# Own spare rows for unused expert tiles, a wait per expert for the weights, and six of eight low weight parts sent early

## The chip, the cores and the metric

The kernel runs on one core of one Trainium2 chip. The metric is device time in microseconds (us), the median of several executions. Before the change it is 1321.93 us (three runs, 1321.51 to 1325.5).

## The reference, cut to what matters

One transformer layer over 1024 tokens of width 512, in float32: a layer norm, linear attention with 32 heads of width 128, a residual, and then a mixture of 8 experts of which each token takes the two with the largest logits.

```python
x = x + _L0_attn_ref(_layernorm(x), qkv_w, out_w, gate_w, norm_w)
h = _layernorm(x)
logits = h @ W_gate + b_gate
_, top_idx = jax.lax.top_k(logits, 2)
y_all = jax.nn.relu(jnp.einsum('bsd,edh->bseh', h, W_e) + b_e)
y = jnp.take_along_axis(y_all, top_idx[..., None], axis=2)
x = x + y.mean(axis=2)
```

For the inputs used, the reference's routing gives the experts 233, 169, 115, 168, 497, 521, 146 and 199 rows, 2048 in all.

## The kernel before

The heads go through a projection and attention pipeline that is bound by TensorE (about 1140 us). Every float32 factor is split into a high and a low part, and a product is three matmuls (helper `three`, L939 to L943). While the heads run, SP also loads the experts' weights piece by piece; they are split, and the parts go back to DRAM (`pieces_at`).

Routing. Per pair of token tiles VectorE computes the choice (`choose`), TensorE the place of each token within its expert's area (`place`), and GpSimd (POOL) sends the normalised rows, 516 floats each with the token's number at column 512, to DRAM with two indirect DMAs per tile (L449, 16 in all, semaphore `scattered`). In `slots_at` each expert has an area of 1024 rows; before that, every row of it was filled with a blank row, whose token number points behind the real outputs (L319, and L332 for one more tile, `DUMMY`). `plan` (L855 to L886) then cuts the filled rows into tiles of 128 rows of one expert. The routing above needs 2, 2, 1, 2, 4, 5, 2 and 2 tiles: 20 of them, numbers 0 to 19, while the program always runs SLOT_TILES = 23. So tiles 20, 21 and 22 are unused; all three read the tile `DUMMY` and are added to the same 128 rows behind the outputs.

Expert stage, for n = 0 to 22. SP reads the tile's number from SBUF into a register and issues the row load (L364, L367; seven row buffers, so load n waits until tile n-7 has been added to the output). TensorE turns the rows (L1192), ScalarE and VectorE make the high and low part (L621, L893), TensorE multiplies (L1209), VectorE adds the bias (L902), ScalarE applies relu and halves (L629), POOL adds the result to the output in DRAM with an indirect DMA (L465). Only additions that can't meet in the same output row may be in flight together. Tiles of one expert hold different tokens; two experts may hold the same token. `after[j]` holds, for tile n, up to which count POOL has to wait on the semaphore of tile n-j-1 (three semaphores in turn, `f_added`): the full count if the expert differs, 16 less if it is the same one. For unused tiles `mine` is zero, so that they always wait for the full count.

Weights of the expert stage. When the last head's projections are done, SP sends the eight high parts to SBUF (L345, 1 MB each), after the last head's attention five low parts (LATE = 5, L351), then the eight tiles of x2 to the output (L354), and only after the last output projection three more low parts (L357) and the biases `be` (L358), because their places in SBUF are in use until then. Then it waits for `plan_ready` and for all 16 scatters (L361, L362). TensorE waits ahead of tile 0 for all 16 weight transfers (L1202, L1203).

Of the kernel before, what the change touches and what calls it, by code (L numbers as in the profile page):

```python
# [40 lines left out]
AHEAD = 7  # L41
TRI = 0
# [40 lines left out]
def layer(nc, x, weights, experts, head_consts, w_gate, b_gate, b_exp, route_consts, out):  # L83
    with ExitStack() as ctx:
        def sb(name, shape, dt=F32):
            return ctx.enter_context(nc.sbuf_tensor(name, shape, dt))

        def here():
            return (nc.sbuf_base + 31) // 32 * 32

        def over(name, shape, place, dt=F32):

            return nc.alloc_sbuf_tensor_at(name, shape, dt, offset=place)
# [4 lines left out]
        def sem(name):  # L98
            return ctx.enter_context(nc.semaphore(name))
# [10 lines left out]
        raw1 = sb("raw1", [P, HC, WCOLS])  # L110
        wh1 = sb("wh1", [P, HC, WCOLS], F32R)
        wl1 = sb("wl1", [P, HC, WCOLS], F32R)
        gh = [sb(f"gh{j}", [P, TOKENS], F32R) for j in range(2)]
        gl = [sb(f"gl{j}", [P, TOKENS], F32R) for j in range(2)]
        v = sb("v", [P, TILES, 2 * HD])
# [9 lines left out]
        kv = [sb(f"kv{j}", [P, HD]) for j in range(2)]  # L125
        sq = [sb(f"sq{j}", [P, HALF]) for j in range(2)]
# [15 lines left out]
        blank = sb("blank", [P, ROW])  # L142
        at_piece = here()
# [25 lines left out]
        mine = sb("mine", [P, SLOT_TILES])  # L169
# [7 lines left out]
        xT = [over(f"xT{j}", [P, HC, P], at_bias + 4 * EXPERTS * HID + 4 * HC * P * j) for j in range(2)]  # L177
# [15 lines left out]
        slots_at = nc.dram_tensor("slots_at", (DUMMY + 1, P, ROW), F32).ap()  # L193
# [15 lines left out]
        weh_in = sem("weh_in")  # L209
        wel_in = sem("wel_in")  # L210
# [67 lines left out]
        LATE = 5  # L278
# [14 lines left out]
        def _(sp):  # L293
# [9 lines left out]
            sp.wait_ge(blank_made, 2)  # L303
# [28 lines left out]
            sp.dma_start(slots_at[DUMMY], blank[:, :]).then_inc(blanked, 16)  # L332

# [6 lines left out]
            def whole(tensor, k, e):  # L340
                return tensor[:, e, :].bitcast(F32).rearrange("p (c h) -> p c h", c=HC), pieces_at[k][HC * e:HC * (e + 1)].rearrange("c p h -> p c h")

            sp.wait_ge(piece_sent, 32 * HEADS)
            for e in range(EXPERTS):
                sp.dma_start(*whole(weh, 0, e)).then_inc(weh_in, 16)  # L345
# [4 lines left out]
            for e in range(LATE):  # L350
                sp.dma_start(*whole(wel, 1, e)).then_inc(wel_in, 16)  # L351
# [4 lines left out]
            for e in range(LATE, EXPERTS):  # L356
                sp.dma_start(*whole(wel, 1, e)).then_inc(wel_in, 16)  # L357
# [3 lines left out]
            sp.wait_ge(plan_ready, 2)  # L361
            sp.wait_ge(scattered, 16 * TILES * TOP_K)  # L362
            for n in range(SLOT_TILES):
                at = nc.sync.value_load(slot_tile[0:1, n:n + 1], min_val=0, max_val=DUMMY)  # L364
                if n >= AHEAD:
                    sp.wait_ge(f_added[(n - AHEAD) % 3], 16 * landed(n - AHEAD))
                sp.dma_start(rows[n % AHEAD][:, :], slots_at[at]).then_inc(rows_in[n % AHEAD], 16)  # L367
# [4 lines left out]
        def _(pool):  # L372
# [8 lines left out]
            nc.gpsimd.iota(blank[:, IDC:IDC + 1].bitcast(I32), [[0, 1]], base=TOKENS,  # L381
                           channel_multiplier=1).then_inc(blank_made, 1)
# [61 lines left out]
            pool.wait_ge(blanked, 16 * (DUMMY + 1))  # L444
# [216 lines left out]
        def _(dve):  # L661
# [193 lines left out]
            def plan():  # L855
# [16 lines left out]
                link(nc.vector.tensor_scalar(mine[:, :], which[:, :], EXPERTS - 0.5, 16.0, ALU.is_lt, ALU.mult))  # L872
# [6 lines left out]
                link(nc.vector.tensor_tensor(start[:, :], which[:, :], start[:, :], ALU.subtract))  # L879
                nc.vector.tensor_scalar(slot_tile[:, :], start[:, :], float(DUMMY), None, ALU.min).then_inc(plan_ready, 1)  # L880
                for j in range(2):
                    link(nc.vector.tensor_tensor(alike[j][:, j + 1:], alike[j][:, j + 1:], mine[:, j + 1:], ALU.mult))
                    link(nc.vector.tensor_tensor(alike[j][:, j + 1:],
                                                 rc[:, AFTER + j * SLOT_TILES + j + 1:AFTER + (j + 1) * SLOT_TILES],
                                                 alike[j][:, j + 1:], ALU.subtract))
                    nc.vector.tensor_copy(after[j][:, j + 1:], alike[j][:, j + 1:]).then_inc(order_ready, 1)  # L886
# [51 lines left out]
        def _(pe):  # L938
# [257 lines left out]
            def expert_tile(n):  # L1196

                e = nc.tensor.value_load(slot_expert[0:1, n:n + 1], min_val=0, max_val=EXPERTS - 1)
                if n == 0:
                    pe.wait_ge(x2_ready, TILES)  # L1200
                    pe.wait_ge(sel_ready, GROUPS)
                    pe.wait_ge(weh_in, 16 * EXPERTS)  # L1202
                    pe.wait_ge(wel_in, 16 * EXPERTS)  # L1203
                if n >= 4:
                    pe.wait_ge(z_ready, n - 3)
                pe.wait_ge(gxl_ready, n + 1)
                for c in range(HC):
                    cols = slice(c * HID, (c + 1) * HID)
                    last = three(ps_out[n % 4][:, :], (gxh[n % 2][:, c, :], gxl[n % 2][:, c, :]),  # L1209
                                 (weh[:, e, cols], wel[:, e, cols]), c == 0, c == HC - 1)  # L1210
                last.then_inc(f_done, 1)
# [145 lines left out]
```

## Time and profile before

| what | us |
|---|---|
| median of the runs | 1321.93 |
| the profiled execution's own time | 1322.88 |
| its span, first to last instruction | 1321.1 |
| first matmul of the head pipeline | 17.73 |
| last indirect DMA of the routing issued | 1202.22 |
| first row load of the expert stage issued | 1212.21 |
| first matmul on expert weights | 1217.87 |
| addition of tile 19 issued | 1294.58 |
| addition of tile 22 issued | 1312.12 |

Times are counted from the span's start. PE is TensorE, ACT ScalarE, DVE VectorE, POOL GpSimd, SP the engine that issues most DMAs; a "q" behind a name is its sequencer. The clock column gives TensorE's granted clock, 1.00 for full speed.

### The profile page before, as it was taken

Reading aid. Unit: us, or ns where it says so; the run is one execution under the profiler, and the core shown is the slowest. Engines: PE = TensorE matmul, PEld = TensorE weight load, DVE = VectorE, ACT = ScalarE, POOL = GpSimd, SP = SyncE. Lnnn points to the kernel's source line nnn. Section 1 sums busy time; section 2 is a strip of 40 time slices with the busy share of each in tenths; the row PEclk is TensorE's granted clock in tenths of the full one; section 3 lists DMA queues with packets and bytes.
Section 4 is the critical chain, followed back from the end, with each engine's and each line's share of the span. In section 5 each row is a group of like instructions: output and inputs, shape, how many; then the busy total and the mean of one; then the engine's idle time right before and its main releaser. Section 6 shows DMA issues by size and latency. Waiting matters only on the chain.

```text
span 1321.1 us, 21975 instructions
## 1 busy us (share of the span) xinstructions
PE 1248.4 (94%) x7356; PEld 1088.9 (82%) x7356; DVE 511.2 (39%) x1078; ACT 458.8 (35%) x954; POOL 292.1 (22%) x225
## 2 busy tenths in 40 slices
PE   5999999999999999999999999999999999973983
PEld 4898888888898988888888889898988888763762
DVE  6233334343434343333334342434343333582431
ACT  4343333334343333333333333333333333340331
POOL 3222112212212222112112212212222121133352
PEclk9999999999999999999999999999999999985997
DMA  6222222212222222222221112222222222698683
GB/s 225 84 85 84 85 84 65 65 59 78 84 84 84 84 84 81 70 84 84 84 84 61 60 65 81 84 84 84 84 84 76 76 84 84 221 320 304 105 161 48
DMA packets 52061, 131.40 MB, mean 99 GB/s; under 512 B 5504, under 2 KB 9728, under 8 KB 47552
## 3 DMA queue, kind: packets, MB, share of 16 engines
q1 hardware_dynamic: 47328, 120.51, 27.7%
q0 software_dynamic: 4704, 10.52, 4.3%
q8 instruction: 16, 0.26, 0.1%
q14 instruction: 13, 0.11, 0.0%
HBM read 84.44 MB, written 46.57 MB: 99 GB/s over the span
## 4 chain that ended last, share of the span: by engine, by line
PE 89%; DMA 4%; DVE 3%; issue 2%; ACT 1%; POOLq 0%; SPq 0%; POOL 0%; DVEq 0%; ACTq 0%
PE ps_proj L941 14%; PE ps_proj L943 14%; PE ps_proj L942 14%; PE ps_vo L941 9%; PE ps_vo L943 9%; PE ps_vo L942 9%; PE ps_o L1010 4%; PE ps_s L968 4%; PE ps_o L1015 4%; PE ps_kv L1005 4%; PE ps_t L966 2%; DMA out<-relu,rows 2%; DMA out<-sq,rows 1%; DMA xs<-x 1%; DVE stats L680 1%
## 5 line engine op out<-in xcount | busy, mean ns | idle before, releaser
L941 PE MATMUL ps_proj<-xl,wh 128*128 128x512 f32 x768 | 324.6, 423 | 1.9 <-DVE xl L697 1.9
L943 PE MATMUL ps_proj<-xh,wl 128*128 128x512 f32 x768 | 303.1, 395 | 0.0
L942 PE MATMUL ps_proj<-xh,wh 128*128 128x512 f32 x768 | 300.5, 391 | 0.0
L520 ACT ACTIVATE kn<-ps_t,cst 128x128 f32<-128x128 f32 x254 | 93.2, 367 | 501.7 <-PE ps_t L966 495.0
L739 DVE TENSOR_TENSOR pm<-ps_s,cst 128x128 f32<-128x128 f32 x254 | 74.0, 292 | 355.2 <-PE ps_s L968 354.7
L419 POOL TENSOR_TENSOR qdT<-qT,cst 128x512 f32<-128x512 f32 x64 | 97.7, 1527 | 396.2 <-ACT qT L552 208.1
L943 PEld LDWEIGHTS ps_proj<-xh,wl 128*128 128x128 f32 x768 | 144.6, 188 | 33.7
L941 PEld LDWEIGHTS ps_proj<-xl,wh 128*128 128x128 f32 x768 | 145.8, 190 | 24.0 <-DVE xl L697 2.8
L942 PEld LDWEIGHTS ps_proj<-xh,wh 128*128 128x128 f32 x768 | 146.0, 190 | 22.6
L407 POOL TENSOR_TENSOR sqacc<-sqacc,sq 128x512 f32<-128x512 f32 x64 | 82.8, 1294 | 366.1 <-ACT sq L505 366.1
L941 PE MATMUL ps_vo<-wl,xh 128*128 128x256 f32 x512 | 154.7, 302 | 0.0
L757 DVE SCALAR_TENSOR_TENSOR kv<-kv,cst,ps_kv 128x128 f32<-128x128 f32 x192 | 66.7, 347 | 222.2 <-PE ps_kv L1005 220.5
L943 PE MATMUL ps_vo<-wh,xl 128*128 128x256 f32 x512 | 145.0, 283 | 0.0
L942 PE MATMUL ps_vo<-wh,xh 128*128 128x256 f32 x512 | 144.6, 283 | 0.0
L702 DVE TENSOR_TENSOR wl<-raw,wh 128x640 fp32r<-128x640 f32 x128 | 122.6, 957 | 13.2 <-ACT wh L494 13.2
L941 PE MATMUL ps_vo<-wl,gh 128*128 128x512 f32 x246 | 107.8, 438 | 0.0
L942 PEld LDWEIGHTS ps_vo<-wh,xh 128*128 128x128 f32 x512 | 97.8, 191 | 0.4
L941 PEld LDWEIGHTS ps_vo<-wl,xh 128*128 128x128 f32 x512 | 97.7, 191 | 0.4
L943 PEld LDWEIGHTS ps_vo<-wh,xl 128*128 128x128 f32 x512 | 97.4, 190 | 0.0
L943 PE MATMUL ps_vo<-wh,gl 128*128 128x512 f32 x246 | 97.3, 395 | 0.0
L494 ACT ACTIVATE wh<-raw 128x640 fp32r<-128x640 f32 x132 | 96.9, 735 | 0.0
L1010 PE MATMUL ps_o<-pm,v 128*128 128x128 f32 x496 | 95.9, 275 | 0.0
(176 smaller groups left out, 1906.7 us busy)
## 6 DMA issues: line engine op xcount, KB each, us to landing
raw<-weights SPq DMA_DIRECT2D x34, 1280.0 KB, 6.8
slots_at<-blank SPq DMA_DIRECT2D x65, 258.0 KB, 7.2
piece<-experts SPq DMA_DIRECT2D x32, 256.0 KB, 2.8
pieces_hi<-piece_hi SPq DMA_DIRECT2D x32, 256.0 KB, 2.0
pieces_lo<-piece_lo SPq DMA_DIRECT2D x32, 256.0 KB, 2.0
weh<-pieces_hi SPq DMA_DIRECT2D x8, 1024.0 KB, 13.9
wel<-pieces_lo SPq DMA_DIRECT2D x8, 1024.0 KB, 13.3
rows<-slots_at SPq DMA_DIRECT2D x23, 258.0 KB, 3.0
```

The lines of the kernel that those rows point to most:

```text
L407: nc.gpsimd.tensor_tensor(sqacc[:, cols], sqacc[:, cols], sq[k][:, :], ALU.add).then_inc(sq_added, 1)
L419: nc.gpsimd.tensor_tensor(qdT[j][:, cols].rearrange("p (c i) -> p c i", i=P), qT[j][:, cols].rearrange("p (c i) -> p c i", i=P), cst[j][:, ...
L494: nc.scalar.activation(wh[j][:, c, 0:cols], raw[j][:, c, 0:cols], ACT.Copy).then_inc(w_hi[j], 1)
L520: nc.scalar.activation(kn[:, :], pst[:, 0:HD], ACT.Copy, scale=cst[prev][:, KD:KD + 1]).then_inc(kn_ready, 1)
L702: nc.vector.tensor_tensor(wl[j][:, c, 0:cols], raw[j][:, c, 0:cols], wh[j][:, c, 0:cols].bitcast(F32), ALU.subtract).then_inc(w_lo[j], 1)
L739: nc.vector.tensor_tensor(pm[:, :], pss[:, 0:P], cst[prev][:, MASK:MASK + P], ALU.mult).then_inc(pm_ready, 1)
L757: nc.vector.scalar_tensor_tensor(kv[(s + 1) % 2][:, :], kv[s % 2][:, :], cst[prev][:, BD:BD + 1], ps_kv[:, 0:HD], ALU.mult, ALU.add).then_ ...
L941: nc.tensor.matmul(ps, stat[0], mov[1], start=first, stop=False)
L942: nc.tensor.matmul(ps, stat[0], mov[0], start=False, stop=False)
L943: return nc.tensor.matmul(ps, stat[1], mov[0], start=False, stop=last)
L968: nc.tensor.matmul(pss[:, 0:P], kT[prev][:, cols], qT[prev][:, cols], start=True, stop=True).then_inc(s_done, 1)
L1010: last = nc.tensor.matmul(o, vs, pm[:, :], start=True, stop=s == 0)
```

## The change

- `slots_at` gets seven spare tiles (DUMMIES = 23 - 16) in place of one, and the output buffer seven tiles of rows behind the real ones. Each spare tile is written at the kernel's start, by two DMAs: 512 zero columns and the 4 columns with token numbers of its own (`spare_ids`, one more iota on POOL). The write of the single `DUMMY` tile at L332 is gone. `plan` no longer clamps the tile number, so that unused tile k has spare tile k.
- In `after`, an unused tile counts as alike to those before it. It then waits for 16 less on both semaphores, and by the rule n >= 3 for tile n-3.
- The weights have a semaphore per expert (`we_in[e]`, 32 when both parts are in). SP reads the first seven tile numbers before it waits for the scatters, issues seven row loads, then waits for expert 0 to 7 in turn and raises `at_hand` each time; then it issues the other row loads. TensorE waits ahead of each tile for `at_hand` >= e+1.
- LATE is 6. The tensor `v` now lies where the low part of expert 5 goes, and two low parts are left for the end. `xT` moves onto `sq`.

```diff
+DUMMIES = SLOT_TILES - TOP_K * TOKENS // P
...
+        v = sb("v", [P, TILES, 2 * HD])
+        wl1 = sb("wl1", [P, HC, WCOLS], F32R)
         wh1 = sb("wh1", [P, HC, WCOLS], F32R)
-        wl1 = sb("wl1", [P, HC, WCOLS], F32R)
...
-        v = sb("v", [P, TILES, 2 * HD])
...
-        xT = [over(f"xT{j}", [P, HC, P], at_bias + 4 * EXPERTS * HID + 4 * HC * P * j) for j in range(2)]
+        xT = [over(f"xT{j}", [P, HC, P], at_sq + 4 * HC * P * j) for j in range(2)]
...
-        LATE = 5
+        LATE = 6
...
-            sp.wait_ge(blank_made, 2)
+            sp.wait_ge(blank_made, 3)
+            for k in range(DUMMIES):
+                sp.dma_start(slots_at[DUMMY + k][:, 0:IDC], blank[:, 0:IDC]).then_inc(blanked, 16)
+                sp.dma_start(slots_at[DUMMY + k][:, IDC:ROW], spare_ids[:, k, :].bitcast(F32)).then_inc(blanked, 16)
...
-            sp.dma_start(slots_at[DUMMY], blank[:, :]).then_inc(blanked, 16)
...
             sp.wait_ge(plan_ready, 2)
+            places = [nc.sync.value_load(slot_tile[0:1, n:n + 1], min_val=0, max_val=DUMMY + DUMMIES - 1)
+                      for n in range(AHEAD)]
             sp.wait_ge(scattered, 16 * TILES * TOP_K)
-            for n in range(SLOT_TILES):
-                at = nc.sync.value_load(slot_tile[0:1, n:n + 1], min_val=0, max_val=DUMMY)
-                if n >= AHEAD:
-                    sp.wait_ge(f_added[(n - AHEAD) % 3], 16 * landed(n - AHEAD))
+            for n in range(AHEAD):
+                sp.dma_start(rows[n][:, :], slots_at[places[n]]).then_inc(rows_in[n], 16)
+            for e in range(EXPERTS):
+                sp.wait_ge(we_in[e], 32)
+                sp.sem_inc(at_hand, 1)
+            for n in range(AHEAD, SLOT_TILES):
+                at = nc.sync.value_load(slot_tile[0:1, n:n + 1], min_val=0, max_val=DUMMY + DUMMIES - 1)
+                sp.wait_ge(f_added[(n - AHEAD) % 3], 16 * landed(n - AHEAD))
                 sp.dma_start(rows[n % AHEAD][:, :], slots_at[at]).then_inc(rows_in[n % AHEAD], 16)
...
-                link(nc.vector.tensor_scalar(mine[:, :], which[:, :], EXPERTS - 0.5, 16.0, ALU.is_lt, ALU.mult))
+                link(nc.vector.tensor_scalar(spare[:, :], which[:, :], EXPERTS - 0.5, None, ALU.is_gt))
...
-                link(nc.vector.tensor_tensor(start[:, :], which[:, :], start[:, :], ALU.subtract))
-                nc.vector.tensor_scalar(slot_tile[:, :], start[:, :], float(DUMMY), None, ALU.min).then_inc(plan_ready, 1)
+                nc.vector.tensor_tensor(slot_tile[:, :], which[:, :], start[:, :], ALU.subtract).then_inc(plan_ready, 1)
                 for j in range(2):
-                    link(nc.vector.tensor_tensor(alike[j][:, j + 1:], alike[j][:, j + 1:], mine[:, j + 1:], ALU.mult))
-                    link(nc.vector.tensor_tensor(alike[j][:, j + 1:],
-                                                 rc[:, AFTER + j * SLOT_TILES + j + 1:AFTER + (j + 1) * SLOT_TILES],
-                                                 alike[j][:, j + 1:], ALU.subtract))
-                    nc.vector.tensor_copy(after[j][:, j + 1:], alike[j][:, j + 1:]).then_inc(order_ready, 1)
+                    link(nc.vector.tensor_tensor(alike[j][:, j + 1:], alike[j][:, j + 1:], spare[:, j + 1:], ALU.max))
+                    nc.vector.scalar_tensor_tensor(
+                        after[j][:, j + 1:], alike[j][:, j + 1:], -16.0,
+                        rc[:, AFTER + j * SLOT_TILES + j + 1:AFTER + (j + 1) * SLOT_TILES],
+                        ALU.mult, ALU.add).then_inc(order_ready, 1)
...
-                    pe.wait_ge(weh_in, 16 * EXPERTS)
-                    pe.wait_ge(wel_in, 16 * EXPERTS)
+                pe.wait_ge(at_hand, e + 1)
```

## Rows read from the trace of the kernel before

**Rows 1.** The profile's page: busy time of each engine, share of the span
```profile
PE 1248.4 (94%) x7356; PEld 1088.9 (82%) x7356; DVE 511.2 (39%) x1078; ACT 458.8 (35%) x954; POOL 292.1 (22%) x225
```
**Rows 2.** Chain of waits from 1200 us: start, us, what
```profile
1201.42 13.66 issue
...
1285.54 6.28 DMA out<-sq,rows
...
1294.58 5.33 DMA out<-relu,rows
...
1300.82 4.98 DMA out<-sq,rows
...
1306.71 4.50 DMA out<-sq,rows
...
1312.12 1.55 POOL out L465
```
**Rows 3.** Timeline of POOL: start, us, instruction, idle before it and its releaser
```profile
1202.22 0.97 POOL L449 DMA_INDIRECT slots_at<-yacc,slots  x1 [0.30 <-issue]
1224.43 1.62 POOL L465 DMA_INDIRECT out<-sq,rows  x1 [21.23 <-ACT sq L629]
...
1272.30 1.55 POOL L465 DMA_INDIRECT out<-sq,rows  x1 [0.69 <-DMA out<-relu,rows]
1274.62 1.55 POOL L465 DMA_INDIRECT out<-relu,rows  x1 [0.76 <-DMA out<-sq,rows]
```
**Rows 4.** Timeline of ScalarE: relu of tile 22
```profile
1299.23 0.63 ACT L629 ACTIVATE relu<-gt 128x512 f32<-128x512 f32 x1 [2.08 <-DVE gt L902]
```
**Rows 5.** SP's instructions at L364 and L367: count, ns min/median/max, first and last
```profile
L364 SPq TENSOR_LOAD <-slot_tile x23: 262/270/1038, 1211.3 to 1281.4; - x23
L367 SPq DMA_DIRECT2D rows<-slots_at x23: 332/337/359, 1212.2 to 1282.9; - x23
```
**Rows 6.** Timeline of SP: start, us, instruction
```profile
6.74 0.62 SPq L302 DMA_DIRECT2D wg<-w_gate  x1
...
1165.25 19.89 SPq L354 DMA_DIRECT2D out<-xs  x8
1185.18 1.93 SPq L357 DMA_DIRECT2D wel<-pieces_lo  x3
1187.16 0.51 SPq L358 DMA_DIRECT2D be<-b_exp  x1
```
**Rows 7.** DMA issues, 1185 to 1212 us: count, KB each, median us to landing
```profile
wel<-pieces_lo SPq DMA_DIRECT2D x3, 1024.0 KB, 12.9
be<-b_exp SPq DMA_DIRECT2D x1, 2048.0 KB, 23.2
```
**Rows 8.** Windows: busy time of each engine (count), PEclk, DMA share, GB/s
```profile
1178.00:1187.00 9.00, 5.86 (x49) 4.93 (x48) 8.21 (x29) 2.92 (x5) 5.43 (x6) 0.96 0.55 183
1190.00:1208.00 18.00, 4.92 (x56) 4.71 (x54) 7.21 (x35) 0.74 (x2) 9.45 (x10) 0.50 1.03 407
```
**Rows 9.** DMA queues, 1204 to 1206 us: packets, MB, share of 16 engines
```profile
q1 hardware_dynamic: 40, 0.66, 76.5%
q0 software_dynamic: 36, 0.15, 18.0%
```
**Rows 10.** Timeline of TensorE: first transposes and first matmul of the expert stage
```profile
1215.08 1.09 PE L1192 MATMUL ps_o<-ident,rows 128*128 128x128 f32 x4 [17.96 <-issue]
...
1217.87 0.79 PE L941 MATMUL ps_vo<-wel,gxh 128*128 x1 [0.41 <-DVE gxl L893]
```
**Rows 11.** Chain of waits, 1216 us on: one matmul step at either clock
```profile
1219.09 0.43 PE ps_vo L943
...
1223.62 0.24 PE ps_proj L943
```
**Rows 12.** DMA traffic from 10 to 20 us
```profile
DMA packets 1350, 2.77 MB, mean 277 GB/s; under 512 B 419, under 2 KB 675, under 8 KB 1222
```
**Rows 13.** Timeline of POOL: first user of the constants that SP loads after L302
```profile
34.61 1.29 POOL L419 TENSOR_TENSOR qdT<-qT,cst 128x512 f32<-128x512 f32 x1
```

More of the change, by code:

```diff
@@ L125, in layer @@
         kv = [sb(f"kv{j}", [P, HD]) for j in range(2)]
+        at_sq = here()
         sq = [sb(f"sq{j}", [P, HALF]) for j in range(2)]
@@ L142, in layer @@
         blank = sb("blank", [P, ROW])
+        spare_ids = sb("spare_ids", [P, DUMMIES, ROW - IDC], I32)
         at_piece = here()
@@ L168, in layer @@
         slot_tile = sb("slot_tile", [P, SLOT_TILES], I32)
-        mine = sb("mine", [P, SLOT_TILES])
+        spare = sb("spare", [P, SLOT_TILES])
         alike = [sb(f"alike{j}", [P, SLOT_TILES]) for j in range(2)]
@@ L192, in layer @@
         ps_lg = [ps_s, ps_kv]
-        slots_at = nc.dram_tensor("slots_at", (DUMMY + 1, P, ROW), F32).ap()
+        slots_at = nc.dram_tensor("slots_at", (DUMMY + DUMMIES, P, ROW), F32).ap()
         pieces_at = [nc.dram_tensor(n, (HEADS, P, HID), F32).ap() for n in ("pieces_hi", "pieces_lo")]
@@ L208, in layer @@
         piece_sent = sem("piece_sent")
-        weh_in = sem("weh_in")
-        wel_in = sem("wel_in")
+        we_in = [sem(f"we_in{e}") for e in range(EXPERTS)]
+        at_hand = sem("at_hand")
         be_in = sem("be_in")
@@ L344, in _ @@
             for e in range(EXPERTS):
-                sp.dma_start(*whole(weh, 0, e)).then_inc(weh_in, 16)
+                sp.dma_start(*whole(weh, 0, e)).then_inc(we_in[e], 16)
             sp.wait_ge(s_done, TILES * HEADS)
@@ L350, in _ @@
             for e in range(LATE):
-                sp.dma_start(*whole(wel, 1, e)).then_inc(wel_in, 16)
+                sp.dma_start(*whole(wel, 1, e)).then_inc(we_in[e], 16)
             for t in range(TILES):
@@ L356, in _ @@
             for e in range(LATE, EXPERTS):
-                sp.dma_start(*whole(wel, 1, e)).then_inc(wel_in, 16)
+                sp.dma_start(*whole(wel, 1, e)).then_inc(we_in[e], 16)
             sp.dma_start(be[:, :, :].rearrange("p e h -> p (e h)"),
@@ L381, in _ @@
             nc.gpsimd.iota(blank[:, IDC:IDC + 1].bitcast(I32), [[0, 1]], base=TOKENS,
+                           channel_multiplier=1).then_inc(blank_made, 1)
+            nc.gpsimd.iota(spare_ids[:, :, :], [[P, DUMMIES], [0, ROW - IDC]], base=TOKENS + P,
                            channel_multiplier=1).then_inc(blank_made, 1)
@@ L443, in _ @@
             pool.wait_ge(ids_made, 1)
-            pool.wait_ge(blanked, 16 * (DUMMY + 1))
+            pool.wait_ge(blanked, 16 * (DUMMY + 2 * DUMMIES))
             for t in range(TILES):
@@ L1352 @@
     aps = [nc.dram_tensor(k, val.shape, F32, kind="ExternalInput").ap() for k, val in arrays.items()]
-    out = nc.dram_tensor("out", (TOKENS + P, HID), F32, kind="ExternalOutput").ap()
+    out = nc.dram_tensor("out", (TOKENS + (1 + DUMMIES) * P, HID), F32, kind="ExternalOutput").ap()
     layer(nc, *aps, out)
```

## The prediction
> **What bounds the kernel now.** I read the page's busy times first: TensorE is busy 94% of the span [rows 1], so nothing that isn't TensorE's own can gain in the head pipeline. The change doesn't touch that pipeline. What it touches lies at both ends, so I read the chain of waits from 1200 us on next, then the timelines of POOL, SP and ScalarE there. The reader is to see that after 1201.42 us TensorE is no longer the bound. First comes a hole of 13.66 us in which nothing computes [rows 2]. Then the end is set by POOL's indirect additions to the output: each tile that may not overlap with the one before waits until that has landed, 4.50 to 6.28 us [rows 2]. From the first addition at 1224.43 [rows 3] to the last at 1312.12 [rows 2] it is 87.7 us for 23 tiles. TensorE's own need per tile at full clock is 12 steps of about 0.23 plus the transposes, 3.2 us [rows 11]: 74 us for 23. The relu of the last tile starts at 1299.23 [rows 4], 12.9 us before its addition is issued. So the stage loses time in two places, the hole and the tail, and each has a part of the change.
>
> **The tail: unused tiles that no longer wait.** Tiles 20, 21 and 22 share output rows, so each waits for the landing of the one before. The chain shows it: tile 19 issued at 1294.58, landing 5.33; tile 20 at 1300.82, landing 4.98; tile 21 at 1306.71, landing 4.50; tile 22 at 1312.12 [rows 2]. From tile 19 to tile 22 it is 17.54 us, of which 14.81 are landings and 2.73 are three gaps of about 0.9 between a landing and the next issue. After the change three conditions are left for an unused tile. (a) POOL must be free of the one before. Additions that needn't wait follow each other at 2.32 us (1272.30 to 1274.62) [rows 3]. So tile 22 can't be issued before 1294.58 + 3 x 2.32 = 1301.5. (b) Tile n-3 must have landed; for tile 22 that is tile 19: 1294.58 + 5.33 + 0.9 = 1300.8, or 1301.8 if it lands in 6.28 like tile 17, with others in flight. (c) The relu must be done: 1299.23 + 0.63 = 1299.9 [rows 4]. So tile 22 goes at 1300.8 to 1301.8; I take 1301.4. That is 10.7 us before 1312.12. What follows the last issue, 1321.1 - 1312.12 = 9.0 us, stays. Two additions in flight beside the last may lengthen its landing: up to 6.28 - 4.50 = 1.8 more, at the least nothing; I take 0.5, as they are issued 2 and 4 us earlier. The tail gives 10.2 us, between 8.5 and 11.3. What is late next is then POOL's pace and the landing of tile 19, with TensorE less than 2 us behind: more than this the tail can't give.
>
> **The hole.** SP's wait for the scatters ends where its first read of a tile number starts, at 1211.3 [rows 5]. The last scatter was issued at 1202.22 and took 0.97 to issue [rows 3]. The 8 us between are a queue of data: from 1190 to 1208 the 16 DMA engines are full (share 1.03) and move 407 GB/s [rows 8]. In that time go three low parts of 1 MB, the 2 MB of `be` (landed 23.2 us after its issue [rows 7], at 1210.4) and most of the scatters. LATE = 6 takes one part (1.05 MB) out of this queue: 1.05 / 0.407 = 2.6 us. Its bounds: nothing, if the scatters are held by something else; or all that a lone transfer leaves: if the last scatter lands as fast as the fastest addition of the chain, 4.50 us after its start, SP is free at 1206.7, 4.6 earlier. I take 2.6, since the engines are full throughout.
>
> The part moves ahead, into the burst after 1156 us. There it costs 2.6 us of DMA time; from 1178 to 1187 the engines are only 0.55 busy [rows 8], which leaves 9 x 0.45 = 4 us free, so the burst's end fits there. SP's issue of the sixth part may hold up the eight output stores behind it by those 2.6 us, but SP has 19.89 us for them, most of it waiting for x2 [rows 6], and the next to need SP is the low part at 1185.18. Without this cover it would cost the same 2.6 us, and the move would be worth nothing.
>
> SP's reads move ahead of the wait. The first took 1.04 us, the others 0.27 [rows 5]. Between SP's release at 1211.3 and the first issue at 1212.2 lie 0.9 us [rows 5]; all but some 0.1 of that is hidden after the change, as `plan` is done by 1201.42 and SP idles. That is 0.8 us, between 0.6 and 0.9. The row loads behind it now come at some 0.42 us (0.337 for the instruction and a little around it) in place of 0.55. This gains nothing more: tile 0 needs only the first.
>
> The start of the stage is so 2.6 + 0.8 = 3.4 us earlier, and all of the stage with it: the first transposes at 1211.7 in place of 1215.08, the first matmul at 1214.5 in place of 1217.87 [rows 10]. The granted clock is 0.50 there before the stage, and steps are 0.43 us until it rises, against 0.24 after [rows 11]. Should it rise at the same moment as before while the work is 3.4 us earlier, half of that would be lost for tiles 0 and 1, 1.7 us; should it rise with the work, nothing. It could as well come luckier, by as much. I take nothing and keep 1.7 for the range.
>
> **The waits per expert.** They replace a wait that ends nothing: the third late part is landed by 1185.18 + 1.93 + 18 at the most and `be` by 1210.4 [rows 6, 7], while TensorE starts transposes only at 1215.08 when rows are there. So this edit is worth nothing. What it adds: SP raises `at_hand` after seven row issues, 7 x 0.42 = 2.9 us after its release, and eight waits with increments of perhaps 0.1 each; the first is at about 1208.7 + 3.1 = 1211.8, the eighth at 1212.6, and tile 0 wants its count at 1214.5. What is queued behind SP's waits is row load 7, which anyhow waits for the addition of tile 0 at about 1221. On TensorE the wait stands ahead of twelve matmuls and the transposes of two tiles on; a register sum and a wait are added per tile. No row shows such a wait's price; between nothing and 0.1 us for each of 20 tiles. The additions are bound by landings and not by TensorE over most of the stage, so at most half of the 2 us would show. I take 0.
>
> **The opening.** Fourteen DMAs are added behind L302, at 7.4 us: at the 0.62 us of that row [rows 6] SP is busy with them for 8.7 us, until 16. Behind them wait the constants and the first weight piece; the first user of the constants starts at 34.61 [rows 13]. The data are 7 x 0.26 = 1.8 MB, 6.6 us at 277 GB/s [rows 12]. Hidden if data already queued go first; if they share the engines with the input tiles, VectorE's start is late by up to 6.6 us. I take 0, as `be` shows order within SP's queue: it landed last, behind parts issued before it [rows 7]. The DMA dropped at L332 and the shorter `plan` (one instruction fewer ahead of the tile numbers, and one for each of the two counts) lie where SP, or VectorE, isn't waited for: 0.
>
> **The sum.** 10.2 + 3.4 = 13.6 us off the profiled execution's 1322.88 (span 1321.1 and 1.8 around it): 1309.3, the span 1307.5. The median of the runs was 0.95 below that execution, so I forecast 1321.93 - 13.6 = 1308.3.
>
> **The rivals.**
> 1. The low part's move gives nothing. In 1204 to 1206 the scatter queue got 0.15 MB against 0.66 MB of SP's queue, in packets of 0.66 MB / 40 = 16 KB, which are those of `be` [rows 9]. With one part fewer ahead of it, `be` starts earlier and slows the scatters in the middle of their sequence; if they don't catch up, SP is released as before. For it speaks the 18.0% share; against it that the sum of both queues stays at 407 GB/s. Time 1308.3 + 2.6 = 1310.9.
> By the Trainium skill (DMA: Bandwidth & Descriptors, Queues, rings and completion order) each DMA engine takes turns between queue rows packet by packet, so that large packets of one queue crowd out the other; by that rule this rival's first half holds, and the shares above agree with it.
> 2. The opening isn't hidden: the blank rows share the engines with the input tiles. 6.6 us late, 1314.9. For it: the engines are in use then [rows 12]. Against it: the order of landing above.
> 3. Slower: the clock doesn't come back. In this stage TensorE waits for rows and additions, and the stretch from 1190 to 1208 ran at 0.50 [rows 8]. At that level a tile takes 12 x 0.43 + 1.09 = 6.2 us in place of 3.2 [rows 10, 11], 3 us more; with 13.6 us won it decides from the fifth tile that runs so beyond those hidden behind landings. A whole stage so would be 20 tiles and the spare three, 23 x 6.2 = 143 us from 1214.5, so 1357 for the last multiplication and some 1367 in all. For it speaks only that TensorE idles before the stage; against it that it idles less than before, and that before the clock rose within the first two tiles.
> 4. More than forecast: the scatters land nearly alone and the clock rises early, 4.6 + 0.8 + 1.7 and 11.3 from the tail: 18.4 us, 1303.5.
>
> **How the numbers follow.** Forecast 0.68, rival 1 0.14, rival 2 0.06, rival 3 0.03, rival 4 0.06, and 0.03 for the change not doing what it says in the tail (unused tiles still in turn: 1318.5). The range: eleven or so landings in turn, between 4.50 and 6.28 each, differ between executions by some us in sum, the runs before by 4 us. From 1304.5 (tail 11.3 and 4.6 from the hole with 0.8, less 0.7 of luck) to 1312.5 (tail 8.5 and 0.8 from SP's reads, nothing from the late part). Within 0.3%, about 4 us, a change can't be told from none. Only rival 3 is slower, the case of unused tiles in turn and part of none lies within 4 us: faster 0.94, same 0.03, slower 0.03.
>
> **What would show it.** Tail: the chain after has no three landings in a row at its end, and tile 22 is issued some 6.8 us after tile 19. Hole: SP's last wait for the scatters ends at about 1208.7, the first row load is issued 0.1 after it, and DMA at 1.0 share ends 2.6 us earlier. Waits per expert: no idle time of TensorE ahead of L1209 beyond that for the low part. Opening: the kernel's first projection matmul as early as before. Wrong if tile 19 to 22 takes over 9 us, if SP's release stays at 1211, or if TensorE's clock is at 0.50 beyond the first two tiles.

## The result and the profile after

The changed kernel takes 1313.4 us (median of four runs, 1313.0 to 1315.02) against 1323.49 (four runs); the ratio is 0.9932, 95% interval 0.9919 to 0.9944. So it is some 9 us faster by the ratio (the two medians are 10.1 apart), where 13.6 were forecast, and 1313.4 lies 0.9 above the range's end of 1312.5. The kernel before took 1321.93 in the runs shown ahead of the prediction; its single runs go from 1320 to 1326, but for one of 2543.24 in the slow state, which enters no ratio. Two further comparisons gave 0.994 (0.9927 to 0.9952) and 0.9926 (0.9912 to 0.9939).

The page of the changed kernel, its first lines (as rows 1):

```profile
span 1311.4 us, 22019 instructions
...
PE 1251.5 (95%) x7356; PEld 1091.3 (83%) x7356; DVE 509.3 (39%) x1075; ACT 459.7 (35%) x954; POOL 292.5 (22%) x226
```

The timeline of POOL after (as rows 3; the last scatter, that is the last indirect DMA of the routing, and the additions of tiles 0, 1 and 19 to 22):

```profile
1202.12 0.97 POOL L461 DMA_INDIRECT slots_at<-yacc,slots  x1 [0.30 <-issue]
1224.29 1.62 POOL L477 DMA_INDIRECT out<-sq,rows  x1 [21.20 <-ACT sq L641]
1227.43 1.57 POOL L477 DMA_INDIRECT out<-sq,rows  x1 [1.52 <-ACT sq L641]
...
1294.83 1.55 POOL L477 DMA_INDIRECT out<-relu,rows  x1 [0.30 <-issue]
1297.04 1.55 POOL L477 DMA_INDIRECT out<-sq,rows  x1 [0.66 <-issue]
1300.01 1.55 POOL L477 DMA_INDIRECT out<-sq,rows  x1 [1.42 <-DMA out<-relu,rows]
1302.74 1.55 POOL L477 DMA_INDIRECT out<-relu,rows  x1 [1.18 <-DMA out<-sq,rows]
```

The 9.7 us between the two spans (1321.1 and 1311.4) divide as follows; the addition of tile 1 before was issued at 1227.59:

| stretch | before | after | gain |
|---|---|---|---|
| span's start to addition of tile 1 | 1227.59 | 1227.43 | 0.2 |
| tile 1 to tile 19 | 66.99 | 67.40 | -0.4 |
| tile 19 to tile 22 | 17.54 | 7.91 | 9.6 |
| tile 22 to the end | 9.0 | 8.7 | 0.3 |

The tail gave nearly what was forecast. The earlier start of the stage gave nothing. SP's reads of tile numbers and row loads (as rows 5):

```profile
L366 SPq TENSOR_LOAD <-slot_tile x7: 267/585/895, 1201.1 to 1206.5; - x7
...
L370 SPq DMA_DIRECT2D rows<-slots_at x7: 332/333/364, 1210.5 to 1213.6; - x7
```

The first row load is issued at 1210.5 in place of 1212.2: 1.7 us earlier and not 3.4. Windows of the changed kernel (as rows 8; clock, DMA share and GB/s are the last three columns):

```profile
1178.00:1187.00 9.00, 8.50 (x49) 7.66 (x49) 7.67 (x31) 3.10 (x6) 4.00 (x4) 0.64 1.01 328
1190.00:1208.00 18.00, 4.83 (x56) 4.61 (x53) 6.68 (x32) 0.65 (x2) 9.37 (x10) 0.50 1.01 394
1208.00:1210.00 2.00, 0.00 (x0) 0.00 (x0) 0.00 (x0) 0.00 (x0) 0.00 (x0) 0.50 0.15 56
1216.00:1222.00 6.00, 5.86 (x15) 4.60 (x16) 0.85 (x2) 0.00 (x0) 0.00 (x0) 0.50 0.23 88
```

The same two last stretches before:

```profile
1208.00:1210.00 2.00, 0.00 (x0) 0.00 (x0) 0.00 (x0) 0.00 (x0) 0.00 (x0) 0.50 0.72 285
1216.00:1222.00 6.00, 5.41 (x19) 4.02 (x19) 1.38 (x2) 1.20 (x2) 0.00 (x0) 0.64 0.67 213
```

The reader sees two things. The moved part filled the stretch from 1178 to 1187 (share 0.55 before [rows 8], 1.01 after), and from 1190 to 1208 the DMA engines are about as full as before (394 GB/s against 407 [rows 8]); from 1208 on they are nearly idle. (In the first row TensorE's clock is 0.64 where it was 0.96 [rows 8], and its 49 matmuls take 8.50 us in place of 5.86; the last scatter isn't issued later for it, 1202.12 against 1202.22.) And TensorE's clock, which before rose within the window from 1216 to 1222 (mean 0.64), stays at 0.50 through all of it after. Tile 0 ran entirely at the lower level: from its first matmul to the next transposes it is 5.28 us (1216.14 to 1221.42) against 4.00 before (1217.87 to 1221.87), and those transposes take 0.91 in place of 0.60. TensorE after (two rows), and the same transposes before:

```profile
1216.14 0.79 PE L952 MATMUL ps_vo<-wel,gxh 128*128 x1 [0.86 <-DVE gxl L904]
1221.42 0.91 PE L1203 MATMUL ps_o<-ident,rows 128*128 128x128 f32 x4
```

```profile
1221.87 0.60 PE L1192 MATMUL ps_o<-ident,rows 128*128 128x128 f32 x4
```

That is the 1.6 us by which the way from the first row load to the addition of tile 1 is longer.

There is a third thing. Between tiles 1 and 19 the clock stayed at 1.00 in the profile before; in the one after it fell for 3.4 us. One window of each, before and after:

```profile
1256.00:1260.00 4.00, 3.26 (x15) 2.19 (x13) 1.08 (x2) 1.12 (x2) 2.58 (x3) 1.00 0.87 153
```

```profile
1256.00:1260.00 4.00, 3.95 (x12) 3.07 (x13) 0.69 (x1) 1.12 (x2) 2.71 (x2) 0.57 0.80 136
```

### The profile page after: what moved, and what is told of

It reads as the page before. It is cut to its first block, busy times and chain, and to the rows that moved or that the text cites. A ratio compares the mean times of both kernels' runs of the same rounds, so it can differ in the third digit from the quotient of the medians.

```text
span 1311.4 us, 22019 instructions
## 1 busy us (share of the span) xinstructions
PE 1251.5 (95%) x7356; PEld 1091.3 (83%) x7356; DVE 509.3 (39%) x1075; ACT 459.7 (35%) x954; POOL 292.5 (22%) x226
## 4 chain that ended last, share of the span: by engine, by line
PE 88%; DMA 4%; DVE 3%; issue 2%; ACT 1%; POOLq 1%; POOL 0%; SPq 0%; DVEq 0%; ACTq 0%
PE ps_proj L952 14%; PE ps_proj L954 14%; PE ps_proj L953 14%; PE ps_vo L952 9%; PE ps_vo L954 9%; PE ps_vo L953 9%; PE ps_s L979 4%; PE ps_o L1021 4%; PE ps_o L1026 4%; PE ps_kv L1016 4%; PE ps_t L977 2%; DMA out<-relu,rows 2%; DMA out<-sq,rows 2%; POOLq L467 1%; DMA raw<-weights 1%
## 5 line engine op out<-in xcount | busy, mean ns | idle before, releaser
L953 PE MATMUL ps_vo<-wh,gh 128*128 128x512 f32 x246 | 96.2, 391 | 0.0
```

Of the source, the lines that this page charges most:

```text
L953: nc.tensor.matmul(ps, stat[0], mov[0], start=False, stop=False)
```

## The experiments

Below, "gap" is the time from the start of the last scatter's issue on POOL to SP's first row load; it measures what holds the stage's start, free of where the pipeline before it ended. It is 9.99 in the kernel before (9.1 without the 0.9 for the read of a tile number) and 8.37 in the changed one. Each ratio is against the kernel before, timed beside the kernel in question. A gap stands for one profile.

**The changed kernel again.**

> The changed kernel again, timed beside the kernel before on the same chip, as the measure for the other kernels sent with it. If the 9 us of the first comparison are the change's own, the ratio is 0.992 to 0.995 again and the row loads start at about 1210.5. The interval from the row-load start to the relu of tile 1 should vary between executions with the moment at which TensorE's clock rises.

1315.22 us, ratio 0.994 (0.9927 to 0.9952). Gap 10.65, additions of tile 1 and 19 at 1226.32 and 1296.69. The clock fell once for 6.8 us inside the stage. The two executions differ by 2.3 us in the gap and by 3 us between tiles 1 and 19, more than I had allowed the terms of the hole. So a gap from one profile isn't a measure by itself; I use it over several kernels that share the stretch.

**Unused tiles wait again.**

```diff
-  tensor_scalar(spare, which, EXPERTS - 0.5, None, ALU.is_gt)
+  tensor_scalar(spare, which, EXPERTS - 0.5, None, ALU.is_lt)
...
-  tensor_tensor(alike[j], alike[j], spare, ALU.max)
+  tensor_tensor(alike[j], alike[j], spare, ALU.mult)
```

> The changed kernel with the old waiting rule for unused tiles (they wait for the full count again), all else as in the changed kernel. Theory: the tail carries nearly all of the gain; so this is 9 to 10 us slower than the changed kernel, 1 us or less faster than the kernel before, and from the issue of tile 19 to that of tile 22 it is about 17.5 us. Rival: the gain comes from an earlier start of the stage; then this keeps half of the gain, 4 us or more.

1323.27 us, ratio 0.9995 (0.9986 to 1.0005): no gain left. The POOL timeline of this kernel, tiles 19 to 22:

```profile
1295.34 1.55 POOL L477 DMA_INDIRECT out<-relu,rows  x1 [0.30 <-issue]
1301.38 1.55 POOL L477 DMA_INDIRECT out<-sq,rows  x1 [4.48 <-ACT relu L641]
1307.25 1.55 POOL L477 DMA_INDIRECT out<-sq,rows  x1 [4.32 <-DMA out<-sq,rows]
1312.80 1.55 POOL L477 DMA_INDIRECT out<-relu,rows  x1 [4.00 <-DMA out<-sq,rows]
```

17.46 us, practically the 17.54 of before. Without the tail's part all others together are worth 0.6 us, between -0.7 and 1.9. The tail carries the gain.

**Three late parts again.**

```diff
-        LATE = 6
+        LATE = 5
```

> The changed kernel with LATE = 5: three low parts at the end again. The prediction's term says 2.6 us slower than the changed kernel. My theory now: the scatters' own pace holds the release of the row loads, so that it is 0.5 to 1.2 us slower only; the queue of SP's data ends 2.6 us later, but the scatters' last packet less than 1.2 us later.

1314.24 us, ratio 0.9926 (0.9913 to 0.994): not slower than the changed kernel beside it. Gap 9.32. In the three profiles with LATE = 5 (before, this, and the tail alone below) the gap without the read is 9.1, 9.3 and 10.4; in six with LATE = 6 and the bias load behind two late parts 8.37, 10.65, 8.30, 8.54, 8.27 and 8.60 (the changed kernel three times, unused tiles in turn, opening spread, matmuls in the hole). The medians are 9.3 and 8.5, and the two groups overlap. So 1 MB less is worth about 0.8 us in the gap by these medians, anything from nothing on by their spread, and nothing that the total shows; 2.6 is not seen.

**The opening's DMAs spread.** The fourteen writes are issued two tiles at a time behind phases 0 to 3.

> The changed kernel with the fourteen writes of spare tiles taken out of the opening and issued by SP two tiles at a time after phases 0 to 3. Theory: the opening's DMAs cost the head pipeline 1.0 us, so that the first projection comes 0.4 us earlier, the second phase's first DMA issue 1.0 us earlier, and the whole is about 1 us faster. Rival: the 1.0 us is difference between executions; then no difference, and the first projection's start doesn't move.

1313.82 us, ratio 0.9923 (0.991 to 0.9936), 0.2% better than the changed kernel beside it; the two intervals overlap, and the repetition below shows the other sign.

**Late parts behind the first row loads.**

```diff
-            for e in range(LATE, EXPERTS):
-                sp.dma_start(*whole(wel, 1, e)).then_inc(we_in[e], 16)
...
             for n in range(AHEAD):
                 sp.dma_start(rows[n][:, :], slots_at[places[n]]).then_inc(rows_in[n], 16)
-            for e in range(EXPERTS):
+            for e in range(LATE):
                 sp.wait_ge(we_in[e], 32)
                 sp.sem_inc(at_hand, 1)
+            for e in range(LATE, EXPERTS):
+                sp.dma_start(*whole(wel, 1, e)).then_inc(we_in[e], 16)
+            for e in range(LATE, EXPERTS):
+                sp.wait_ge(we_in[e], 32)
+                sp.sem_inc(at_hand, 1)
```

> The changed kernel with its two late low parts issued behind the first seven row loads (and behind the increments for experts 0 to 5); the biases stay ahead of the scatters' wait. Theory A (shown so far by LATE making no difference): in the hole the scatters are held by the biases' 16 KB packets and by a slow last engine, not by the amount of data; then removing two more parts moves the release of the row loads by under 1 us. Theory B, the prediction's own (the sum of data over 407 GB/s): release 4 us or so earlier, down to the scatters' own floor of about 1207.

1306.51 us, ratio 0.9876 (0.9861 to 0.9891). The gap is 4.30:

```profile
1199.51 0.97 POOL L464 DMA_INDIRECT slots_at<-yacc,slots  x1 [0.30 <-issue]
1203.81 3.47 SPq L368 DMA_DIRECT2D rows<-slots_at  x7
```

Theory A, by which this should have moved the release by less than 1 us, is wrong: 2 MB less give 4 us. But the run takes away two things at once, since without those parts ahead of it the bias load also passes 2 MB earlier, while few scatters are out. This is also where the wait per expert, which TensorE never feels in the changed kernel, has a use: experts 6 and 7 come last, so their parts may land while the stage runs. TensorE waits for no weights here either.

**The bias load behind the row loads too.** As the last, with the bias load ahead of the late parts there, and VectorE's wait for it ahead of the first bias addition.

> As the last, with the bias load too issued behind the first row loads (VectorE waits for it ahead of the first bias addition). SP's queue is then empty while the scatters run. Theory A: release at about 1206 to 1207.5, 3 to 4 us earlier than in the changed kernel, and nearly all of it seen here and not in the run before. Theory B: no more than half a microsecond earlier than the run before. If neither moves the release, the scatters' own pace on their queue is the bound. In the total at most the same amount shows, less what the later rise of TensorE's clock takes.

1310.39 us, ratio 0.991 (0.9896 to 0.9925): 3 to 4 us worse than the run before. Gap 3.77, hardly shorter. VectorE shows what the bias load costs now (timeline of this kernel):

```profile
1218.94 0.69 DVE L916 TENSOR_TENSOR gt<-ps_vo,be 128x512 f32<-128x512 f32 x1 [8.21 <-PE ps_proj L958]
```

The row names TensorE, which had been done with tile 0 for long; what came last was the bias load, issued at 1208.65 behind seven row loads and landed 9.2 us later, at 1217.9. The gap can't show what the empty queue is worth, as SP has no wait for the scatters left in this profile: its seven reads of tile numbers end after them. So 3.8 us is the least that the gap can be, and the reads set it, not the scatters.

**Matmuls in the hole.**

```diff
+            pe.wait_ge(x2_ready, TILES)
+            for k in range(11):
+                nc.tensor.matmul(ps_vo[:, :], ident[:, :], xs[:, 0, :], start=True, stop=True)
             pe.wait_ge(plan_ready, 2)
             turn_rows(0)
```

> The changed kernel with eleven extra matmuls (128x128 by 128x512, float32, into an output bank that is free, results unused) between the last routing matmul and the first row transposes, so that TensorE isn't idle in the hole. Theory C: the clock level at the stage's start takes back what the earlier start wins; then the clock is 1.00 when tile 0 starts, its twelve steps take 2.8 us in place of 5.1, and the addition of tile 1 is issued some 3 us earlier, and the total is 2 to 3 us less. Rival: additions are bound elsewhere; then tile 0 is faster and the total the same.

1312.86 us, ratio 0.9924 (0.991 to 0.9938). Inconclusive: the extra matmuls ended at 1208.43, 3.75 us ahead of the first transposes at 1212.17, and the clock was back at 0.50 from about 1212 on, when tile 0 began.

**Three edits together** (spread opening, bias load and late parts behind the rows, matmuls in the hole).

> Three edits on the changed kernel together: the spare tiles' writes spread after phases 0 to 3, biases and late parts behind the first row loads, and the extra matmuls in the hole. If the parts are independent and theories A and C hold: 1 + 3.5 + 2.5 us less than the changed kernel, about 1307; if only the clock counts, about 1311.

1310.74 us, ratio 0.9906 (0.9893 to 0.992). The clock is 1.00 at tile 0, but tile 0 then waits for the biases as above; nothing is won over the run with the bias load late.

**The faster kernel again.**

> The kernel with the two late low parts behind the first seven row loads once more, as the measure for the next ones on the same chip. If its lead over the changed kernel is real, the ratio to the kernel before is 0.986 to 0.989 again, with the first row load 4 to 5 us after the start of the last scatter's issue.

1307.06 us, ratio 0.9877 (0.9863 to 0.9891); gap 3.96. The lead holds.

**With the opening spread.**

> That kernel with the fourteen writes of spare tiles taken out of the opening and spread after phases 0 to 3. Theory: the opening costs 0.5 to 1 us, so this is about 0.7 us faster. Rival: no cost; no difference beyond the interval.

1308.1 us, ratio 0.9888 (0.9874 to 0.9902), on the same chip 1 us above the last. In the first comparison the edit looked 1.4 us better. Together: no cost of the opening that these runs can tell from nothing. The 1.0 us by which the changed kernel's head pipeline ended later in its profile (SP's first high part at 1138.27 against 1137.31) isn't a cost of the change as such: over thirteen profiles with the writes in the opening that time lies between 1136.55 and 1138.27, with them spread it is 1136.96, 1137.35 and 1136.58. Half a microsecond may be in it; the totals don't show it.

**Matmuls in the hole of the faster kernel.**

> That kernel with eleven extra matmuls in the hole, which here end just as the first rows arrive (in the run with eleven in the changed kernel they ended 3.75 us before and the clock was at 0.50 again for tile 0). Theory C: the clock is 1.00 at tile 0, its twelve steps take 2.8 us and not 5.1, the addition of tile 1 is issued 2 to 3.5 us earlier and the total falls by 2 to 3 us. Rival: the clock falls during tiles 0 to 4 all the same, or the additions' landings set the pace anyway; total within 1 us.

1307.14 us, ratio 0.988 (0.9865 to 0.9894): no difference in the median, though one of its four runs was 1303.58. That one has the profile. Its windows, and under them those of the kernel without the extra matmuls:

```profile
1207.00:1212.00 5.00, 3.95 (x18) 2.45 (x17) 1.29 (x2) 1.19 (x2) 0.00 (x0) 1.00 0.96 318
1212.00:1218.00 6.00, 6.00 (x32) 4.98 (x31) 2.71 (x4) 2.23 (x4) 1.62 (x1) 1.00 1.05 358
```

```profile
1207.00:1212.00 5.00, 2.35 (x9) 1.98 (x10) 1.29 (x2) 1.20 (x2) 0.00 (x0) 0.50 0.99 315
1212.00:1218.00 6.00, 6.00 (x23) 4.77 (x23) 1.42 (x3) 1.12 (x2) 0.00 (x0) 0.74 1.01 362
```

Here the extra matmuls end at 1207.7, with the arrival of the first rows. At 1.00 instead of 0.50 and 0.74 TensorE does 32 matmuls in the second window in place of 23. From the first row load to the addition of tile 1 it is 13.63 us against 15.88. So the clock's level at the stage's start is worth some 2.2 us there, by one profile of each. That it is so in the total isn't shown: the other three runs took 1306.51 to 1307.99, and they have no trace.

**The tail's part alone.** LATE = 5, TensorE waits ahead of tile 0 for `at_hand` = 8, the tile numbers are read behind the scatters' wait.

> The kernel before with the tail's part alone: own spare tiles (written in the opening as in the changed kernel) and no wait for unused tiles. LATE is 5, TensorE waits ahead of tile 0 for all weights, the tile numbers are read behind the scatters' wait. Theory: the whole gain of the change is this part; 1314 to 1315. The prediction's sum would have it 3.4 us slower than the changed kernel, at about 1318.

1317.66 us (1314.2 to 1320.16), ratio 0.9959 (0.9943 to 0.9974). Less than the whole change, by 3 to 4 us, but the kernel isn't the kernel before plus one part: the count is raised by SP behind all seven row loads, and with a read ahead of each they take 7 us from 1212.11. TensorE's timeline shows it waiting for SP:

```profile
1216.33 1.12 PE L1202 MATMUL ps_o<-ident,rows 128*128 128x128 f32 x4 [0.39 <-DMA rows<-slots_at]
1220.04 0.79 PE L951 MATMUL ps_vo<-wel,gxh 128*128 x1 [2.59 <-SPq L372]
```

TensorE idles 2.59 us at this place, against 0.41 before [rows 10], so 2.2 of the difference is this wait, which neither kernel has. Corrected for it the tail's part alone stands at about 1315.5, near the theory; the correction is a difference of rows and not a run. As measured, 1317.66 is what the prediction's sum gives (about 1318). So this run alone doesn't settle it; the run with unused tiles in turn does, where all other parts together gave 0.6 us.

**The bias load first.** What stayed open was why 1 MB less gave 0.8 us and 2 MB more gave 4. The order of two issues alone is changed:

```diff
-            for e in range(LATE, EXPERTS):
-                sp.dma_start(*whole(wel, 1, e)).then_inc(we_in[e], 16)
             sp.dma_start(be[:, :, :].rearrange("p e h -> p (e h)"),
                          b_exp.broadcast_to([P, EXPERTS * HID])).then_inc(be_in, 16)
+            for e in range(LATE, EXPERTS):
+                sp.dma_start(*whole(wel, 1, e)).then_inc(we_in[e], 16)
```

> The changed kernel with one change of order: SP issues the bias load ahead of the two late low parts, not behind them; the same data in the same hole. Theory P (place of the large packets): the biases' packets now pass while few scatters are out, and the last scatters share the engines with 2 KB packets of the weights; the first row load comes 5 to 6.5 us after the start of the last scatter's issue in place of 8.4, and the total is 2 to 3 us less. Theory M (amount): the same 8 to 9 us and the same total.

1310.52 us (1308.05 to 1315.41), ratio 0.9911 (0.9892 to 0.9929), against 1313.2 for the control beside it; the intervals of the two ratios overlap, so the total doesn't show a gain. The gap is 6.41:

```profile
1202.18 0.96 POOL L461 DMA_INDIRECT slots_at<-yacc,slots  x1 [0.31 <-issue]
1208.59 3.48 SPq L370 DMA_DIRECT2D rows<-slots_at  x7
```

The same data in the same hole, and the gap is 2 us shorter, below all six with the other order (8.27 to 10.65); it is one profile. DMA queues from 1200 to 1204 us (packets, MB, share of 16 engines), first of the changed kernel, then of this one:

```profile
q1 hardware_dynamic: 105, 1.36, 80.0%
q0 software_dynamic: 107, 0.35, 21.8%
```

```profile
q0 software_dynamic: 209, 0.71, 52.3%
q1 hardware_dynamic: 351, 0.69, 48.0%
```

In the changed kernel SP's queue sends 13 KB a packet there and takes four fifths; the scatters, of which the last ones are just issued, get 0.35 MB. With the bias load gone by, they get twice as much, although all queues together move less (351 GB/s against 429).

**The bias load alone out of the hole.**

> The changed kernel with the bias load alone moved behind the first row loads (VectorE waits for it ahead of the first bias addition); the two late parts stay ahead. The same 2 MB leave the hole as in the run with the late parts behind the rows. Theory M: first row load 4 to 4.5 us after the start of the last scatter's issue, as there. Theory P: about 4 us too, and with 2 KB packets only. So this run tells whether 2 MB of small packets alone hold the scatters back: if it comes out at 5.5 us or more, they do, and place isn't all. The total is not better for it by as much, since tile 0 waits for the biases.

1310.73 us, ratio 0.9903 (0.9889 to 0.9917). Gap 4.16, near the 3.8 that SP's reads allow. How long the last scatter itself takes from issue to landing (the last number) tells more; here for the control below, for this kernel, and for the one with bias load and late parts both behind the rows:

```profile
slots_at<-yacc,slots POOLq DMA_INDIRECT x1, 8.4
```

```profile
slots_at<-yacc,slots POOLq DMA_INDIRECT x1, 4.0
```

```profile
slots_at<-yacc,slots POOLq DMA_INDIRECT x1, 2.9
```

In the second run of the kernel with only the late parts behind the rows it is 3.8. So 2 MB issued in this place, be it the weights in small packets or the biases in large ones, cost the last scatter about 1 us, and all 4 MB with the biases last cost 5.5.

**The control beside them.**

> The changed kernel once more as the measure: ratio 0.992 to 0.995, first row load 8.3 to 10.7 us after the start of the last scatter's issue.

1313.2 us, ratio 0.9926 (0.9912 to 0.9939); gap 8.60.

## Why the prediction was wrong

**Where it held.** The tail: forecast 10.2, measured 9.6 and 0.3 behind it. Tile 22 was to go 6.8 us after tile 19 and went 7.91 after; in the other profiles with the new rule it is 6.60 to 7.81, with 6.98 for the changed kernel again and 6.96 for the control. Tile 19 had landed 5.2 us after its issue, at 1300.0, so what held tile 22 (1302.74) was POOL's own pace, 2.21, 2.97 and 2.73 us per addition where I had put 2.32. Waits per expert: in the changed kernel's profile TensorE waits for none (ahead of its first matmul it waits 0.86 us for VectorE's `gxl`); no run takes them out alone. Opening: nothing that can be told. The last landing wasn't longer: 8.66 us from the last issue to the end against 9.0.

**The term that failed most: 2.6 us for 1 MB less.** I divided bytes by the rate of full engines (1.05 / 0.407), as if SP's wait ended when the queue of all data ended. It ends when the last scatters have landed, and those stand in a queue of their own. The trace shows the two apart. SP's data ended earlier, the scatters' hardly. After 1204 SP's queue had 1.27 MB left to move in the kernel before and 0.25 MB in the changed one, yet the scatters' queue is at work until 1208 and beyond in both. While the bias load passes, the scatters get about a fifth of the engines (18.0% [rows 9], 21.8% above), and once it is over they run alone. Alone they don't fill the engines. DMA queues from 1206 to 1208 us, first of the kernel before, then of the changed one:

```profile
q1 hardware_dynamic: 45, 0.56, 65.2%
q0 software_dynamic: 81, 0.24, 30.2%
```

```profile
q0 software_dynamic: 181, 0.58, 77.9%
q1 hardware_dynamic: 7, 0.07, 7.7%
```

0.29 MB per us at share 0.78, and from 1208 to 1210 share 0.15 (above), where before it was 0.72. The saved data show as idle engines at the end of the hole. That the order of the packets matters by itself, the bias load first shows (gap 8.5 to 6.4, one profile); that the gain isn't proportional to the amount, the three sizes show: about 0.8 us for the first MB, some 4.3 for the next two, with which the gap is near the 3.8 us that SP's reads set. This is rival 1, to which I gave 0.14, and its mechanism was written down with its row [rows 9]. I set it aside because the sum of both queues stayed at 407 GB/s. That was the wrong witness: it tells that the engines are full, not whose data they carry. The Trainium skill (DMA: Bandwidth & Descriptors, Queues, rings and completion order) has each engine alternate between queue rows packet by packet. The changed kernel's 105 packets of 13 KB against 107 of 3 KB, with 80.0% against 21.8% of the engines, agree with it; the 351 of 2 KB against 209 of 3 KB with the bias load first are not one for one. It spoke for rival 1.

The bound of this term was right (nothing to 4.6 us). What I took as its value lay above the middle. The range's slow end (1321.93 - 8.5 - 0.8 = 1312.6) already gives this term nothing, so this term alone didn't bring the time out of the range. What it leaves out is the clock: I had written that its 1.7 us are kept for the range, and the slow end holds none of them. With them it would have been 1314.3, and 1313.4 inside; but the forecast of 13.6 would still have been 3.2 to 5.7 too much.

**The term of 0.8 us for SP's reads ahead of the wait.** It came: from SP's release to the first row load it is some 0.2 us in place of 0.9. But there are two corrections. The reads are not free: seven of them start from 1201.1 to 1206.5, some 0.9 us apart, with 0.27 to 0.9 for the load itself. Before, row loads with a read each were 1.1 us apart and not 0.55, which I had not looked up; after, without reads between them, they are 0.52 apart and not 0.42. And when the release comes earlier the reads are the next bound: in the kernel with late parts behind the rows the last read starts at 1202.6, SP's wait for the scatters is only 0.6 us, and the first row load goes at 1203.8; with the bias load behind them too there is no wait left.

**The term set to nothing: the clock, 1.7 us.** I had given the case (work earlier, rise not earlier) its size and kept it out of the sum. In the changed kernel's profile it took 1.6 us: first row load to addition of tile 1 is 16.94 us against 15.38 before. In four more profiles with LATE = 6 (the changed kernel twice, unused tiles in turn, opening spread) it is 15.7, 16.9, 16.0 and 16.1, in each longer than in the one profile before. So over five profiles 0.3 to 1.6 us of the earlier start is given back there. Where it was 1.6 the clock even rose later than before, at 1222.0 against 1220.3, though the work came earlier; in the changed kernel again it rose at 1219.4.

**The term that the sum didn't have: tiles 1 to 19.** The sum let all of the stage move with its start. The stretch from the addition of tile 1 to that of tile 19 is 66.99 us in the one profile before and 67.15 to 70.9 in the sixteen others. Rival 3 in its full form, a stage at the lower clock, didn't happen, but its mechanism did in part, and so did the sign that I had named, a clock of 0.50 beyond the first two tiles. In the profile before the clock doesn't fall in this stretch. It doesn't either in two others (67.15 and 68.53 us: the faster kernel with the extra matmuls, and the bias load first). It is at 0.50 for 3.4 us in seven (67.2 to 69.4 us, the first profile of the changed kernel and the control among them), for 4.3 in one (67.7) and for some 7 in six (69.3 to 70.9, the changed kernel again among them). On the whole the stretch is longer where the fall is, by some 2 to 3 us from none to the longest; which of the two brings the other, and whether the earlier start has a part in it, no run here settles.

The sum with what the runs show: 9.9 for the tail and its end, 0.8 for the data, 0.8 for the reads, less 0.3 to 1.6 for the clock at the start: 9.9 to 11.2. Measured are 7.9 to 9.8 by the three ratios (0.994, 0.9932, 0.9926), and 8.8 to 10.4 by the differences of the medians. The rest, up to some 2 us, has the size of what tiles 1 to 19 lost, but one profile before is too few to say that it is that.

## What to carry to other kernels

When a wait ends on one queue's data, ask what share that queue gets at the end, and place large packets of others away from its last transfers; an average rate over both queues prices nothing. Loads that aren't needed at once go behind the first loads that are: the two late parts behind the row loads gave 1306.5 to 1307.1 us (0.9877), some 6 to 7 us on top of the change, of which the gap explains a little over 4. And a stage that starts earlier may start at a lower clock: here tile 0 ran wholly at 0.50.

## What the runs showed of the hardware

- The scatters' queue got 21.8% of the engines (0.35 MB in 4 us) beside 13 KB packets and 52.3% (0.71 MB) beside 2 KB packets of the other queue; all queues together moved 429 and 351 GB/s.
- The last scatter of 16 landed 2.9 us after its issue with the other queue empty, after 3.8 to 4.0 with 2 MB of loads issued in the hole, after 8.1 and 8.4 with 4 MB, the large packets last, and after 10.3 with 5 MB (the tail's part alone).
- Reading a number from SBUF into an SP register took 0.27 us as a rule in the kernel before (median 0.59 in the changed one, ahead of the wait) and up to 1.04. The changed kernel's seven reads came 0.9 us apart; a read and a row load in turn took 1.1 us before.
- In the hole, eleven extra matmuls brought the clock to 1.00; when they ended 3.75 us ahead of the next work, it was at 0.50 when tile 0 began, and when they ended with its arrival, it was at 1.00.
- Of three profiled executions of the changed kernel, the time between two fixed points of the stage (additions of tiles 1 and 19) was 67.4, 70.4 and 68.7 us.
